# ALiBi attention: row sums from a column of ones in the values, and five of eight transposed-weight copies on ScalarE

## What was changed

The zero padding of the values (32 columns a head, 16 used) gets a one in column 16, so row 16 of each head's 32 output partitions becomes the row sum. ScalarE's exponential no longer accumulates. After ScalarE has copied a group's result, a new step `add_up` on TensorE multiplies four 128x128 tiles of it with four columns of the identity, which gives the sums as 128x16 in the projection bank; VectorE's reciprocal reads them there. Inversion, spread and scaling are queued later: SPREAD goes from 10 to 15, SCALE from 12 to 17. ScalarE takes units 1, 3, 5, 6, 7 of each eight copies of the transposed weights, VectorE units 0, 2, 4.

```diff
--- before.py
+++ after.py
@@ -1756,8 +1756,10 @@
     R = 6
     TURN = 4
     VALUE = TURN + HQ+3
-    SPREAD = VALUE - 1
+    ADD_UP = VALUE + 1
+    SPREAD = ADD_UP + 3
     SCALE = SPREAD + 2
+    ACT_TURNS = (1, 3, 5, 6, 7)
     OUT_STEPS = (TURN + 2, VALUE - 1, VALUE - 1, VALUE - 1)
     PT = 10
     PV = TPB // 2
@@ -1776,7 +1778,6 @@
         s = [sb(f"c_s{j}", [P, T]) for j in range(R)]
         pT = [sb(f"c_pT{j}", [P, TPB, P]) for j in range(PT)]
         nmax = sb("c_nmax", [P, R])
-        sums = sb("c_sums", [P, G, TPB, HQ])
         inverse = sb("c_inverse", [P, G, TPB, HQ])
 
         oraw, wide = whole[0:2], whole[2]
@@ -1785,6 +1786,7 @@
         bank_t = [ps(f"c_bank_t{j}", [P, T]) for j in range(2)]
         bank_o = [ps(f"c_bank_o{j}", [P, T]) for j in range(2)]
         bank_p = ps("c_bank_p", [P, T])
+        ones_ready, summed = sem("c_ones_ready"), sem("c_summed")
         zeros_ready, x_biased = sem("c_zeros_ready"), sem("c_x_biased")
         table_ready = sem("c_table_ready")
         p_written, p_drained = sem("c_p_written"), sem("c_p_drained")
@@ -1816,6 +1818,8 @@
         @block.gpsimd
         def _(pool):
             nc.gpsimd.memset(Vb[:, :, :, :], 0.0).then_inc(zeros_ready, 1)
+            pool.wait_ge(zeros_ready, 1)
+            nc.gpsimd.memset(Vb[:, :, :, DA:DA + 1], 1.0).then_inc(ones_ready, 1)
 
             def widen(g):
 
@@ -1886,6 +1890,7 @@
                 last.then_inc(p_written, 1)
             pe.wait_ge(aw.rest, aw.REST)
             pe.wait_ge(p_drained, FIRST)
+            pe.wait_ge(ones_ready, 1)
 
             def scores(u):
                 g, it, a = place(u)
@@ -1922,11 +1927,19 @@
                 if it == TPB - 1 and j == TPB - 1:
                     last.then_inc(o_written, 1)
 
-            def spread(g):
-
-                pe.wait_ge(widened, g + 1)
+            def add_up(g):
+
+                pe.wait_ge(o_taken, g + 1)
                 if g:
                     pe.wait_ge(oT_ready, g)
+                for it in range(TPB):
+                    last = nc.tensor.matmul(bank_p[:, it * HQ:(it + 1) * HQ], oraw[g % 2][:, it * P:(it + 1) * P],
+                                            ident[:, DA::SLOT], start=True, stop=True)
+                last.then_inc(summed, 1)
+
+            def spread(g):
+
+                pe.wait_ge(widened, g + 1)
                 for it in range(TPB):
                     last = nc.tensor.matmul(bank_p[:, it * P:(it + 1) * P],
                                             wide[:, it * P:(it + 1) * P],
@@ -1947,6 +1960,8 @@
                     values(u - VALUE)
                 if 0 <= u - TURN < UNITS:
                     turn(u - TURN)
+                if u % GU == ADD_UP and u >= GU:
+                    add_up(u // GU - 1)
                 if u % GU == SPREAD and u >= GU:
                     spread(u // GU - 1)
 
@@ -1974,9 +1989,8 @@
                     act.wait_ge(s_taken, u + 1)
                     g, it, a = place(u)
                     nc.scalar.activation(s[u % R][:, :], s[u % R][:, :], ACT.Exp, scale=-1.0,
-                                         bias=nmax[:, u % R:u % R + 1],
-                                         accum_out=sums[:, g, it, a:a + 1]).then_inc(exp_done, 1)
-                if 0 <= u - TURN < UNITS and (u - TURN) % 2:
+                                         bias=nmax[:, u % R:u % R + 1]).then_inc(exp_done, 1)
+                if 0 <= u - TURN < UNITS and (u - TURN) % 8 in ACT_TURNS:
                     take_turn(u - TURN)
                 v = u - VALUE
                 if v >= 0 and v % GU == GU - 1:
@@ -2052,8 +2066,9 @@
                                       ).then_inc(t_taken[u % 2], 1)
 
             def invert_sums(g):
-                dve.wait_ge(exp_done, GU * (g + 1))
-                nc.vector.reciprocal(inverse[:, g, :, :], sums[:, g, :, :]).then_inc(inverted, 1)
+                dve.wait_ge(summed, g + 1)
+                nc.vector.reciprocal(inverse[:, g, :, :], bank_p[:, 0:TPB * HQ].rearrange("p (i a) -> p i a", a=HQ)
+                                     ).then_inc(inverted, 1)
 
             def scale_values(g):
                 dve.wait_ge(o_taken, g + 1)
@@ -2063,11 +2078,11 @@
             for u in range(UNITS + SCALE):
                 if u < UNITS:
                     take_scores(u)
-                if 0 <= u - TURN < UNITS and (u - TURN) % 2 == 0:
+                if 0 <= u - TURN < UNITS and (u - TURN) % 8 not in ACT_TURNS:
                     take_turn(u - TURN)
                 if 0 <= u - TURN < 8 and (u - TURN) % 2:
                     cut_part(3, (u - TURN) // 2)
-                if u >= GU and u % GU == TURN - 1:
+                if u >= GU and u % GU == ADD_UP + 1:
                     invert_sums(u // GU - 1)
                 if (u - SCALE) % GU == GU - 1 and u >= SCALE:
                     scale_values((u - SCALE) // GU)
```

More of the change, by code:

```diff
@@ L1923, in values @@
                     last.then_inc(o_written, 1)
+            def add_up(g):
+                pe.wait_ge(o_taken, g + 1)
+                if g:
+                    pe.wait_ge(oT_ready, g)
+                for it in range(TPB):
+                    last = nc.tensor.matmul(bank_p[:, it * HQ:(it + 1) * HQ], oraw[g % 2][:, it * P:(it + 1) * P],
+                                            ident[:, DA::SLOT], start=True, stop=True)
+                last.then_inc(summed, 1)
             def spread(g):
                 pe.wait_ge(widened, g + 1)
-                if g:
-                    pe.wait_ge(oT_ready, g)
                 for it in range(TPB):
```

## The computation

```python
q = (x @ Wq.T + bq) * d ** -0.5;  k = x @ Wk.T + bk;  v = x @ Wv.T + bv    # 16 heads, d = 16
scores = einsum('bihd,bjhd->bhij', q, k) + slopes[:, None, None] * -abs(pos_i - pos_j)
probs = softmax(scores, axis=-1)
out = einsum('bhij,bjhd->bihd', probs, v).reshape(b, t, e) @ Wo.T + bo
```

## Where the time went without the edit

| what | value |
|---|---|
| time, 3 runs | 1161.26 us (1153.01 to 1168.05) |
| profiled execution, span of its slowest core | 1166.8 us (cores 1138.3 to 1166.8) |
| PE, DVE, ACT, POOL busy in the whole span | 86%, 57%, 40%, 28% |
| the 64 exponentials begin | 801.0 us to 884.6 us |
| exponential 128x512 (L1976), mean, and the read of its row sum | 717 ns, 188 ns |
| scores with table (L2044), mean, and the read of the extremum | 685 ns, 82 ns |
| copy of transposed weights by VectorE (L2051), mean | 690 ns |
| reciprocal of a group's sums (L2056), mean | 248 ns |
| widening of a group's inverses by POOL (L1825), mean | 610 ns |
| granted TensorE clock, core 2 (slowest) and core 6 | 0.918, 0.947 |

### Profiler output for the unedited kernel

The page is one execution under the profiler, slowest core; times in us unless marked ns, Lnnn a source line. Parts: engine busy times, 40 slices in busy tenths (PEclk is TensorE's granted clock), DMA queues, the critical chain, the costliest instruction groups (busy, mean ns, idle before and its releaser), DMA issues. The chain is left out here.

```text
span 1166.8 us, 24888 instructions; the slowest of 8 cores (1138.3 to 1166.8 us)
## 1 busy us (share of the span) xinstructions
PE 1007.7 (86%) x9900; PEld 730.9 (63%) x9914; DVE 668.2 (57%) x1553; ACT 464.5 (40%) x1347; POOL 331.0 (28%) x169
## 2 busy tenths in 40 slices
PE   5777889877998888997688799985999899998998
PEld 3266776666866667666587655553556466666665
DVE  3868777776677766878564232266774333334433
ACT  3534635445445345453453221114773334333111
POOL 2564351644425433436434100044600000000000
PEclk9888999988899889998998799996888799997999
DMA  4361220512214222202320302313720004000431
GB/s 120 120 197 63 97 96 14 166 45 93 67 62 131 70 84 74 73 19 73 106 80 1 108 28 82 98 37 109 219 72 1 0 1 151 1 1 1 115 108 55
DMA packets 56066, 88.54 MB, mean 76 GB/s; under 512 B 6192, under 2 KB 25104, under 8 KB 55952
## 3 DMA queue, kind: packets, MB, share of 16 engines
q1 hardware_dynamic: 55680, 86.69, 23.5%
q10 hardware_dynamic: 272, 0.26, 0.1%
HBM read 82.74 MB, written 4.19 MB: 75 GB/s over the span
## 5 line engine op out<-in xcount | busy, mean ns | idle before, releaser
L621 POOL TENSOR_TENSOR KQ<-KT,dec 128x2048 f32<-128x2048 f32 x28 | 132.2, 4720 | 128.2 <-PE bankQ L818 110.8
L752 ACT ACTIVATE R<-ktm 32x128 f32<-32x128 f32 x320 | 98.2, 307 | 154.4 <-DVE ktm L1287 151.4
L818 PE MATMUL bankQ<-KQ 128*128 128x128 f32 x896 | 138.9, 303 | 5.4 <-issue 5.1
L818 PEld LDWEIGHTS bankQ<-KQ 128*128 128x128 f32 x896 | 122.6, 210 | 15.8 <-issue 12.2
L818 PE MATMUL bankP<-XT,W 128*128 128x512 f32 x192 | 99.6, 644 | 20.5 <-DVEq L1111 18.5
L1244 DVE TENSOR_TENSOR Bl<-bankQ,mask 128x256 f32<-128x256 f32 x112 | 46.8, 418 | 58.5 <-PE bankQ L818 56.6
L1595 PE MATMUL e_bank_d<-e_dn,e_hT 128*128 128x256 f32 (+1 forms) x288 | 77.1, 398 | 0.0
L818 PE MATMUL bankD<-Ysb,R 128*32 128x32 f32 (+2 forms) x2304 | 63.3, 210 | 13.5 <-issue 13.5
L1646 DVE TENSOR_TENSOR e_hT<-e_sg,e_bank_u 128x512 f32<-128x512 f32 (+2 forms) x54 | 27.2, 507 | 82.4 <-PE e_bank_u L1581 68.6
L818 PEld LDWEIGHTS bankP<-XT,W 128*128 128x128 f32 x192 | 35.2, 203 | 57.4 <-issue 27.7
L818 PE MATMUL bankY<-ktm,Bl 128*32 128x32 f32 x2560 | 40.9, 204 | 31.4 <-DVE Aqk L1245 19.4
(11 more groups left out here) (286 smaller groups left out, 2147.0 us busy)
## 6 DMA issues: line engine op xcount, KB each, us to landing
dec<-decay SPq DMA_DIRECT2D x144, 256.0 KB
e_gu<-in_L_ffn_gate_up SPq DMA_DIRECT2D x18, 368.0 KB, 3.1
e_gu<-in_L_ffn_gate_up SPq DMA_DIRECT2D x9, 512.0 KB, 3.4
e_dn<-in_L_ffn_down SPq DMA_DIRECT2D x36, 128.0 KB, 3.3
l_W<-in_L_ffn_kv_wT SPq DMA_DIRECT2D x8, 512.0 KB, 9.2
decay<-KQ SPq DMA_DIRECT2D x9, 256.0 KB, 2.0
W<-in_L_attn_Wv SPq DMA_DIRECT2D x4, 512.0 KB, 4.4
W<-in_L_attn_Wk SPq DMA_DIRECT2D x4, 512.0 KB, 5.4
```

Source lines behind the costliest of these rows:

```text
L621: nc.gpsimd.tensor_tensor(KQ[k % 2][:, 0, :], KT[:, :], d, ALU.mult).then_inc(scaled, 1)
L752: last = nc.scalar.activation(out[near(j), :, near(j)], source[near(j), :, :], ACT.Copy)
L818: return nc.tensor.matmul(out, lhsT, rhs, start=first, stop=last)
```

## A guess before measuring

The prediction took TensorE to bound the attention loop on throttled and unthrottled cores alike. Its terms, +3 for add_up, +3 for the last group and -1.5 for returned waits, gave about +4.5 us: 1164 us, range 1152 to 1176.

## Timing with the edit

Run time went up by 0.64%.

The changed kernel took 1165.99 us, the kernel before 1158.01 us (medians of 20 runs each, taken together). The ratio is 1.0064, with a 95% interval of 1.0036 to 1.0092: a small slowdown, 0.6%, or about 7 us (4 to 11). In some executions the cores of one die, or of both, had a lower granted clock and took longer; the ratios here are of the other executions, which is why they differ a little from the quotient of the medians.

A forecast was written before the change was run, and what follows sets the result against it.

The forecast's parts named there:

- no change by 2%: Whole kernel: time within 2% of before, chance 0.93; faster by over 2% 0.03, slower by over 2% 0.04.
- TensorE bounds the loop and freeing the others buys little: Attention loop: TensorE busy 20.4 or 21 of 21 us, VectorE about 15, ScalarE 18, so a unit lasts as TensorE needs.
- The new matmuls for the sums (add_up): Three groups inside the attention loop: new TensorE weight loads cost 0.8 to 1.2 us a group, about 3 us.
- The tail: Last group, behind the output projections: a serial chain of 4.2 us, less 1.2 us of spread, moves the end some 3 us.
- A return of 1 to 2 us from TensorE's waits for ScalarE's exponentials: Whole attention loop: TensorE waits 3.7 us for ScalarE; a slightly shorter exponential chain returns 1 to 2 us.
- +3 +3 -1.5: Whole kernel: add_up in the loop, later end of the last group, and returned waiting, together about +4.5 us, or 0.4%.
- ScalarE's three copies in a row: Loop: could stall TensorE each eight units; with chain stalls at group ends, some 1185 us; over 2% slower had chance 0.04.

## Review

### Why the prediction was right, and where a term of it missed

Predicted were 1164 us, no change by 2%, and a small slowdown of about 4.5 us; measured were 1165.99 us against 1158.01 us, ratio 1.0064 (1.0036 to 1.0092). The direction and the order of size came from the mechanism. That the absolute time is met within 2 us is luck: 1164 is only 2.7 us above the 1161.26 us known then, not 4.5, and the longer series put the kernel before at 1158.01 us. The main cause of the slowdown is that work was taken from two engines with time to spare and new work put on TensorE, which bounds the attention loop, and into the chain behind its last values: with only the copies moved to ScalarE the kernel kept its time (ratio 0.9993, 0.9960 to 1.0026), and at full clock the attention block grew from 89.19 to 95.27 us in the changed kernel, 2.4 us of it by the new matmuls inside the loop and 3.2 us behind the last values.

- That TensorE bounds the loop and freeing the others buys little: right. A unit (one head and one tile of queries) takes 1.16 us at full clock in every variant, although VectorE and ScalarE fell from 18.0 us each of 21 to 15.9 and 16.3. The Trainium skill, "Perfetto Trace Analysis", section "Identifying the Most-Contended Engine", calls the busy share of matmuls no good measure of how close TensorE is to its roofline, and advises the share of peak FLOP/s and the busy share of weight loads. Here, before the change, the matmul rows were busy 21 of 21 us and the weight loads 12 of 21. On another question, which engine sets the length of a unit, the first number pointed right: no relief of the other engines shortened it.
- The new matmuls for the sums (add_up) at 0.8 to 1.2 us for each group, 3 us in the loop: the price of one right at its lower end, the sum 0.6 us too high. It is 0.81 us, three times 2.43 us. The term came from the spread, TensorE's transposes of the widened inverses, which has as many weight loads; its price was read on a core with a granted clock of 0.81, as 1.2 us, and is 0.89 us in the loop at full clock. Few columns behind a load make it hardly cheaper.
- The tail, from the last block of values to the last projection, at +3 us, because the new chain stands behind projections that had hidden the scaling: right, +3.19 us (6.98 to 10.17 us). With projections put between the steps of the chain 2.3 us of it went, the rest being add_up's own.
- A return of 1 to 2 us from TensorE's waits for ScalarE's exponentials: this is the step that failed. The sum had "+3 +3 -1.5", and of the -1.5 there is 0.1 us: the first ten units took 8.90 us instead of 8.99 us, and with the scaling one unit later the loop took 74.6 us, where 73.1 + 2.43 - 0.89 is 74.7 us. With the copies moved alone the block took 89.35 us instead of 89.2 us. The wait of 3.7 us that the term was taken from does not lie in the steady loop: 2.3 us of it fall in the first units and 1.4 us behind the last scores. On a core at full clock it is 2.7 us in the first units, 0.6 us behind the last scores, and nothing between. In the first units VectorE is the engine without a gap (9.3 of the first 10 us, all that follow its first scores), and ScalarE waits for it; so when ScalarE fell from 8.06 to 7.26 us there, TensorE's 2.7 us stayed. Over the block the wait grew on such a core from 3.3 to 4.8 us, by the stalls of the next point among others.
- A term that the sum didn't have: two stalls of TensorE of 0.47 us. The scaling had moved from a step in which ScalarE copies to one in which VectorE does. There VectorE copies, scales and only then takes the next scores, so the exponential and the transposes behind it come late. With only the spread and the scaling queued later in the old kernel the stalls were there too (units of 1.72 us instead of 1.16), and with the scaling one unit later in the changed kernel they were gone (loop 74.6 instead of 75.5 us). The prediction had named ScalarE's three copies in a row as the danger; with alternating copies the stalls stayed at 1.63 us a unit, so those copies do no harm.

With the measured terms, add_up 2.43, stalls 0.94, tail 3.19, -0.4 for the spread, which now fills a gap behind the last scores, and -0.1 for the first units, the sum is 6.1 us. The predicted 4.5 us is that near only as add_up's 0.6 us too much offset part of the missing stalls and of the return that did not come. The whole time says about 7 us with an interval of 4 to 11. The rest of about 1 us is not settled: the first scores begin anywhere between 791 and 804 us on the cores of the kernel before, and a difference so small can't be seen behind that.

### What to carry to other kernels

Before moving work between engines, find the engine that sets the length of a loop's step, and count what lands on it: relief elsewhere was worth 0.1 us here, and a few small matmuls cost the full price of their weight loads. A result that needs a chain across four engines should be started while the bounding engine still has other work to do, above all after the last iteration; putting independent work between the steps gave back 2.3 of 3.2 us. Look up where in time a wait lies before counting on its return: the one of 3.7 us lay at the two ends of the loop, and in the first units another engine, VectorE, held it up. When a step moves in an in-order queue, look at what else that engine does in the same step: a scaling beside a copy on the same engine cost 0.47 us of stall, one unit later none.

### What the runs showed of the hardware

- At full clock the attention loop is very regular: 73.1 us from first to last scores on all six such cores of the kernel before, and 83.4 us on the two whose granted clock was 0.81 there. Differences of 0.2 us can be read from one profile, when whole times of the same kernel spread over 15 us.
- A matmul with 128x128 fp32 weights and 4 moving columns took as long as its two weight loads: 8 passes in 0.81 us, where 8 passes with 128 columns took 0.89 us.
